# Channel order of the shifted copy in an eight-core convolution kernel

## The diff under test

The row of `shifted` that holds a channel is changed. Within each 32 channels, channel 8b+e (b from 0 to 3, e from 0 to 7) goes to row 4e+b. The offsets and the weights of the first layer are brought to that order by four small matmuls with a permutation matrix, into the PSUM of `slot1`; each row's start address in HBM is computed from its channel; the group statistics for those rows come from a matrix with permuted columns (`spread_mean`). Empty lines and some unchanged ones are cut.

```diff
--- before.py
+++ after.py
@@ -65,6 +65,11 @@
+QUADRANT, SPREAD = 32, 8
+SPREAD_STEP = QUADRANT // SPREAD
...
@@ -101,6 +106,8 @@
...
         group_mean = sb("group_mean", [P, C])
+        spread_mean = sb("spread_mean", [P, C])
+        spread = sb("spread", [P, C])
...
@@ -122,9 +129,13 @@
...
         offs = sb("offs", [P, 2], i32)
-        offs_f = sb("offs_f", [P, 2])
-        flat_shift = sb("flat_shift", [P, 1])
-        unmoved = sb("unmoved", [P, 1])
+        offs_f = sb("offs_f", [P, 2, 2])
+        flat_shift = sb("flat_shift", [P, 2])
+        unmoved = sb("unmoved", [P, 2])
+        row = sb("row", [P, 1], i32)
+        row_parts = sb("row_parts", [P, 3], i32)
+        row_channel = sb("row_channel", [P, 2])
...
@@ -139,6 +150,8 @@
...
+        spread_ready, spread_done = sem("spread_ready"), sem("spread_done")
...
@@ -361,7 +374,8 @@
...
-            nc.gpsimd.iota(start[:], [[CHUNK, CHUNKS]], base=HALO, channel_multiplier=PLANE).then_inc(starts_ready, 1)
+            nc.gpsimd.iota(row[:], [[0, 1]], base=0, channel_multiplier=1).then_inc(starts_ready, 1)
+            nc.gpsimd.iota(start[:], [[CHUNK, CHUNKS]], base=HALO, channel_multiplier=0).then_inc(starts_ready, 1)
...
@@ -479,35 +493,59 @@
             V = nc.vector
             V.memset(to_other[LOW, :], float(C * PLANE))
             V.memset(to_other[HIGH, :], -float(C * PLANE))
             V.memset(x1_sums[:, :, 1, SQUARES:], 0.0)
+            dve.wait_ge(starts_ready, 1)
+            V.tensor_scalar(row_parts[:, 0:1], row[:], SPREAD_STEP - 1, None, ALU.bitwise_and)
+            V.tensor_scalar(row_parts[:, 1:2], row[:], P - QUADRANT, None, ALU.bitwise_and)
+            then(V.tensor_scalar(row_parts[:, 2:3], row[:], QUADRANT - SPREAD_STEP, None, ALU.bitwise_and))
+            then(V.scalar_tensor_tensor(row_channel[:, 0:1], row_parts[:, 0:1], float(SPREAD), row_parts[:, 1:2],
+                                        ALU.mult, ALU.add))
+            then(V.scalar_tensor_tensor(row_channel[:, 1:2], row_parts[:, 2:3], 1 / SPREAD_STEP, row_channel[:, 0:1],
+                                        ALU.mult, ALU.add))
+            V.scalar_tensor_tensor(to_other[:], row_channel[:, 1:2], float(PLANE), to_other[:], ALU.mult, ALU.add)
+            def in_spread_order(t):
+                return t.rearrange("p (q b e) -> p q e b", q=C // QUADRANT, e=SPREAD)
+            def by_rows(t):
+                return t[:].rearrange("p (q e b) -> p q e b", q=C // QUADRANT, e=SPREAD)
+            dve.wait_ge(params_loaded, 32)
+            V.tensor_scalar(by_rows(spread), in_spread_order(params[:, IDENTITY:IDENTITY + P:HALVES]), 1.0, None, ALU.mult)
             dve.wait_ge(offsets_loaded, 32)
-            then(V.tensor_copy(offs_f[:], offs[:]))
-            then(V.scalar_tensor_tensor(flat_shift[:], offs_f[:, 0:1], float(W), offs_f[:, 1:2], ALU.mult, ALU.add))
+            V.tensor_copy(offs_f[:, 0, :], offs[:]).then_inc(spread_ready, 1)
+            V.tensor_scalar(identity[:], params[:, IDENTITY:IDENTITY + P:HALVES], 1.0, None, ALU.mult)
+            V.tensor_scalar(group_mean[:], params[:, SAME_GROUP:SAME_GROUP + P:HALVES], 1 / HALVES, None, ALU.mult)
+            V.tensor_scalar(by_rows(spread_mean), in_spread_order(params[:, SAME_GROUP:SAME_GROUP + P:HALVES]),
+                            1 / HALVES, None, ALU.mult)
+            V.tensor_scalar(group_share[:], params[:, SAME_GROUP:SAME_GROUP + P:HALVES], 1 / (HALVES * PLANE), None,
+                            ALU.mult).then_inc(matrices_ready, 1)
+            dve.wait_ge(spread_done, 1)
+            then(V.tensor_copy(offs_f[:, 1, :], slots[1][:, 1, 0:2]))
+            then(V.scalar_tensor_tensor(flat_shift[:], offs_f[:, :, 0], float(W), offs_f[:, :, 1], ALU.mult, ALU.add))
             then(V.tensor_scalar(unmoved[:], flat_shift[:], 0.0, None, ALU.is_equal))
-            then(V.scalar_tensor_tensor(gather_shift[:], unmoved[:], SKIPPED, flat_shift[:], ALU.mult, ALU.add))
+            then(V.scalar_tensor_tensor(gather_shift[:], unmoved[:, 1:2], SKIPPED, flat_shift[:, 1:2],
+                                        ALU.mult, ALU.add))
             then(V.tensor_tensor(gather_shift[:], gather_shift[:], to_other[:], ALU.add))
-            dve.wait_ge(starts_ready, 1)
+            dve.wait_ge(starts_ready, 2)
             for n in range(PAIRS):
                 V.tensor_scalar(index[:, n, :], start[:], gather_shift[:], float(n * HALVES * IMAGE),
                                 ALU.add, ALU.add).then_inc(index_ready, 1)
-            dve.wait_ge(params_loaded, 32)
-            V.tensor_scalar(identity[:], params[:, IDENTITY:IDENTITY + P:HALVES], 1.0, None, ALU.mult)
-            V.tensor_scalar(group_mean[:], params[:, SAME_GROUP:SAME_GROUP + P:HALVES], 1 / HALVES, None, ALU.mult)
-            V.tensor_scalar(group_share[:], params[:, SAME_GROUP:SAME_GROUP + P:HALVES], 1 / (HALVES * PLANE), None,
-                            ALU.mult).then_inc(matrices_ready, 1)
...
                     past, op = ((0.0, ALU.is_lt), (float(PAD - 1), ALU.is_gt))[side]
-                    V.tensor_scalar(row_mask[:, side, k:k + 1], offs_f[:, 0:1], float(k), past, ALU.add, op)
-                    V.tensor_scalar(col_mask[:, side, k:k + 1], offs_f[:, 1:2], float(k), past, ALU.add, op)
-            w0_rows = params[:, W0_ROW:W0_ROW + C]
-            then(V.tensor_scalar(w0_unmoved[:], w0_rows, unmoved[:], None, ALU.mult))
-            then(V.tensor_tensor(w0_moved[:], w0_rows, w0_unmoved[:], ALU.subtract))
+                    V.tensor_scalar(row_mask[:, side, k:k + 1], offs_f[:, 1, 0:1], float(k), past, ALU.add, op)
+                    V.tensor_scalar(col_mask[:, side, k:k + 1], offs_f[:, 1, 1:2], float(k), past, ALU.add, op)
+            V.tensor_scalar(w0_unmoved[:], params[:, W0_ROW:W0_ROW + C], unmoved[:, 0:1], None, ALU.mult)
+            w0_spread = slots[1][:, 0, 0:C]
+            then(V.tensor_scalar(w0_moved[:], w0_spread, unmoved[:, 1:2], None, ALU.mult))
+            then(V.tensor_tensor(w0_moved[:], w0_spread, w0_moved[:], ALU.subtract))
...
@@ -782,7 +820,7 @@
...
                 for rows, others in ((LOW, HIGH), (HIGH, LOW)):
-                    ins = nc.tensor.matmul(bank[others, SWAPPED_STATS:SWAPPED_STATS + 3], group_mean[rows, :],
+                    ins = nc.tensor.matmul(bank[others, SWAPPED_STATS:SWAPPED_STATS + 3], spread_mean[rows, :],
...
                 ins.then_inc(stats_ready, 1)
@@ -833,8 +871,15 @@
...
+            pe.wait_ge(spread_ready, 1)
+            pe.wait_ge(params_loaded, 32)
+            for rows in (LOW, HIGH):
+                nc.tensor.matmul(slots[1][rows, 0, 0:C], spread[rows, :], params[rows, W0_ROW:W0_ROW + C],
+                                 start=True, stop=True)
+                ins = nc.tensor.matmul(slots[1][rows, 1, 0:2], spread[rows, :], offs_f[rows, 0, :], start=True, stop=True)
+            ins.then_inc(spread_done, 1)
             pe.wait_ge(matrices_ready, 1)
-            pe.wait_ge(params_loaded, 32)
             for rows in (LOW, HIGH):
                 nc.tensor.matmul(stats_bank("stats", 0)[rows, GROUP_BIAS:GROUP_BIAS + 1], group_mean[rows, :], bias_in[rows, :],
                                  start=True, stop=True)
```

## The computation

```python
# layer 0
x_padded = jnp.pad(x, ((0, 0), (0, 0), (P, P), (P, P)))          # P = A_MAX = 3
h_idx = (P + offsets[:, 0])[:, None] + jnp.arange(h)[None, :]
w_idx = (P + offsets[:, 1])[:, None] + jnp.arange(w)[None, :]
sampled = x_padded[:, c_idx[:, None, None], h_idx[:, :, None], w_idx[:, None, :]]
out = jnp.einsum('bchw,co->bohw', sampled, weight) + bias[None, :, None, None]
...
x = x + _L0_conv_ref(_gn(x), L0_conv_weight, L0_conv_bias, L0_conv_offsets)   # _gn: 32 groups
# layer 1
x = x + _L1_conv_ref(_gn(x), L1_conv_weights)                    # einsum('oc,bchw->bohw')
```

```python
if 0 <= c < c_in / 2:
    ac = math.floor(2 * a_max / c_in * c)
else:
    ac = math.floor(2 * a_max - 2 * a_max / c_in * c)
angle = c * 2 * math.pi / t                                     # c_in = 64, a_max = 3, t = 8
dh = round(ac * math.cos(angle))
dw = round(ac * math.sin(angle))
```

## Baseline

| What | Value |
|---|---|
| time, median of 3 | 250.56 us (249.04 to 250.82) |
| the profiled execution, its time | 248.16 us |
| its span, slowest of 8 cores | 246.4 us (237.8 to 246.4) |
| TensorE busy (matmuls) | 163.0 us, 66% |
| VectorE busy | 159.4 us, 65% |
| ScalarE busy | 111.9 us, 45% |
| GpSimd busy | 41.6 us, 17% |
| bytes moved by DMA | 69.15 MB, mean 281 GB/s |
| chain that ended last, DMA | 40% |
| chain that ended last, TensorE | 33% |

### Profiler output for the unedited kernel

The page is one execution under the profiler, slowest core; times in us unless marked ns, Lnnn a source line. Parts: engine busy times, 40 slices in busy tenths (PEclk is TensorE's granted clock), DMA queues, the critical chain, the costliest instruction groups (busy, mean ns, idle before and its releaser), DMA issues.

```text
span 246.4 us, 3941 instructions; the slowest of 8 cores (237.8 to 246.4 us)
## 1 busy us (share of the span) xinstructions
PE 163.0 (66%) x1508; PEld 80.9 (33%) x1508; DVE 159.4 (65%) x388; ACT 111.9 (45%) x145; POOL 41.6 (17%) x48
## 2 busy tenths in 40 slices
PE   0030049997105668996999998575999999689200
PEld 0020025542002224341545643142646544236100
DVE  3978752747984269999738779936387787427300
ACT  2020001994700138577757795465144666546300
POOL 8933700000640011121110001611000000000000
PEclk9999999999955999999999999979799999899955
DMA  5999999994999997598999998999997468597996
GB/s 82 286 320 347 305 311 327 336 325 190 308 299 331 317 337 252 208 305 296 266 312 345 303 321 249 318 310 316 304 345 249 165 151 248 202 257 251 308 332 197
DMA packets 13267, 69.15 MB, mean 281 GB/s; under 512 B 3032, under 2 KB 3160, under 8 KB 13248
## 3 DMA queue, kind: packets, MB, share of 16 engines
q1 hardware_dynamic: 9056, 51.63, 66.2%
q0 software_dynamic: 4032, 17.27, 21.6%
q10 hardware_dynamic: 160, 0.00, 0.0%
HBM read 51.63 MB, written 25.69 MB: 314 GB/s over the span
## 4 chain that ended last, share of the span: by engine, by line
DMA 40%; PE 33%; DVE 8%; issue 4%; ACT 3%; SPq 2%; POOL 2%; another core or an unknown queue 1%; POOLq 0%
DMA shifted<-in_x,index 20%; DMA pairs<-in_x 14%; PE slot L748 10%; PE l_slot L723 10%; PE slot L703 9%; DMA out<-pairs 6%; DVE pairs L617 4%; DVE bn L515 2%; POOL shifted L381 2%; ACT pairs L408 2%; PE slot L723 2%; SPq L319 1%; ACT square_out L397 1%; PE l_slot L724 1%
## 5 line engine op out<-in xcount | busy, mean ns | idle before, releaser
L748 PE MATMUL slot<-pairs,w_plain 64*64 64x448 f32 x200 | 89.0, 573 | 8.2 <-DVE pairs L617 6.7
L749 PE MATMUL slot<-pairs,w_plain 64*64 64x448 f32 x200 | 89.1, 574 | 0.0
L703 PE MATMUL slot<-shifted,w_swapped 64*64 64x448 f32 x200 | 86.3, 556 | 3.1 <-remote 3.0
L704 PE MATMUL slot<-shifted,w_swapped 64*64 64x448 f32 x200 | 86.8, 558 | 0.0
L723 PE MATMUL l_slot<-pairs,w_scaled 64*64 64x448 f32 x200 | 79.1, 568 | 0.7 <-ACT pairs L408 0.7
L724 PE MATMUL l_slot<-pairs,w_scaled 64*64 64x448 f32 x200 | 79.0, 568 | 0.0
L515 DVE BATCH_NORM_STATS2 bn<-pairs 128x6 f32<-128x448 f32 x112 | 61.8, 612 | 5.7 <-DMA pairs<-in_x 5.7
L397 ACT ACTIVATE square_out<-pairs,shift_guess 128x1792 bf16<-128x1792 f32 (+1 forms) x32 | 51.2, 1599 | 25.2 <-DVE pairs L617 24.2
L617 DVE TENSOR_SCALAR_CACHE_REDUCE pairs<-slot,bias 128x896 f32<-128x896 f32 x39 | 44.7, 1145 | 26.0 <-PE slot L704 25.8
L381 POOL DMA_INDIRECT shifted<-in_x,index x28 | 28.0, 998 | 128.0 <-PE slot L704 58.2
L408 ACT ACTIVATE pairs<-l_slot,bias 128x896 f32<-128x896 f32 x39 | 37.8, 994 | 13.7 <-PE l_slot L724 13.7
(11 more groups left out here) (97 smaller groups left out, 163.5 us busy)
## 6 DMA issues: line engine op xcount, KB each, us to landing
pairs<-in_x SPq DMA_DIRECT2D x28, 896.0 KB, 17.0
out<-pairs SPq DMA_DIRECT2D x28, 448.0 KB, 6.6
out<-pairs SPq DMA_DIRECT2D x12, 896.0 KB, 7.4
out<-pairs SPq DMA_DIRECT2D x8, 224.0 KB, 4.8
shifted<-in_x,index POOLq DMA_INDIRECT x28, 24.4
params<-in_parameters SPq DMA_DIRECT2D x2, 119.5 KB, 3.5
offs<-in_offsets ACTq DMA_DIRECT2D x2, 0.5 KB, 2.6
```

What stands on the lines that cost most here:

```text
L703: nc.tensor.matmul(into[HIGH, :], weight[LOW, :], piece[LOW, :], start=False, stop=True)
L704: ins = nc.tensor.matmul(into[LOW, :], weight[HIGH, :], piece[HIGH, :], start=False, stop=True)
L748: nc.tensor.matmul(into[LOW, :], weight[LOW, :], piece[LOW, :], start=True, stop=False)
L749: ins = nc.tensor.matmul(into[HIGH, :], weight[HIGH, :], piece[HIGH, :], start=True, stop=False)
```

## Measured

Change in run time: -3.4%.

| | before | after |
|---|---|---|
| time, median of 4 | 249.8 us (248.84 to 250.82) | 243.61 us (240.76 to 245.35) |
| profiled execution, its time | 248.16 us | 240.76 us |
| its span, slowest core | 246.4 us | 239.0 us |

The kernel became faster: the ratio after to before is 0.966, with a 95% interval of 0.957 to 0.975, which is 8.5 us (249.8 x 0.034; by the interval 6.2 to 10.8 us). All ratios, and the times in the table of the experiments (241.3 us for the kernel after), leave out slow executions (one half of the chip behind the other at a lower granted clock, or the whole over 1.5% above the kernel's fastest), and the spans in that table are medians over the cores that were granted more than 0.87 of the clock.

The account below looks back on a forecast made before the run. DMA was taken to bound the kernel where the change acts: 250.6 us, less 9 on two gathers, plus 1 for the prologue, made 242.6 us. It predicted 242.0 us, between 232 and 250.

Parts of the forecast that it names:

- The terms of the forecast: Whole kernel: 250.6 us, less 9 us on two gathers, plus 1 us for the new prologue, is 242.6 us.
- those blocks of four rows: Gathers: each engine assumed to move four rows and four more 32 rows on; fullest engine from eight rows to six.
- The bound of 20 us: Busiest DMA engine: packets fall from 242 us to 222 us, so 20 us at most can be won.
- The two gathers on the chain: First and second pair's gathers, 24.75 and 25.26 us: a quarter off gives 12.5 us, of which 9 us counted.
- The prologue: Kernel start: TensorE round trip and some 12 small VectorE operations delay the index by 3 us, costing 1 us.
- The strongest way to the other side: Whole kernel: HBM at 314 GB/s limits, packets only stretch, prologue and collisions cost 2 us, 252.5 us; no separate chance given.

## Looking back

### Why the prediction was right, and which of its terms were mis-sized

The forecast was 242.0 us (232 to 250); measured were 243.6 us. The gain was forecast as 8.6 us (250.6 to 242.0); by the ratio of 0.966 it is 8.5 us, with 6.2 to 10.8 us as its 95% interval. The terms of the forecast add up to 242.6 us, and the other 0.6 us has no term, so the agreement to 0.1 us is partly luck.

**The cause.** The main cause of the gain is the uneven share of moved channels among the sixteen DMA engines. Channels 0 to 10 and 54 to 63 are not moved, and before the change the channels stood in the rows in order. An engine has rows 4k to 4k+3 and 32+4k to 32+4k+3 of a half, so four engines had eight rows to move and eight had four. The gather's semaphore rises in sixteen steps, read as one from each engine when it is done, and the steps fall into the groups that the rows per engine predict. In the first pair's last gather the last engine finished 15.4 us behind the first; after the change, with five or six rows each, 6.6 us. Two orders that leave the fullest engine at eight rows, the old one (0.997 times the time before) and one with neighbours some 32 rows apart (1.003), had none of the gain. Two other orders with at most six rows, one of them with neighbouring channels side by side, had all of it: the median core spans were 236.9 and 236.7 us, where the kernel before had 243.6 and 243.3 us beside them. With all rows gathered, so that every order gives eight rows to each engine, the new order took 260.7 us and the old one 258.9 us (median core spans 255.6 and 255.1 us). The steps tell which engines are late; whether the engine itself or something on the way to its rows is slow, no run tells apart.

**The mapping.** The prediction assumed those blocks of four rows. This was right: the sixteen steps fell into groups of ten, two and four before, and of four, two and ten in the two other even orders, as counting the moved rows of each block predicts.

**What waits for the last engine.** The prediction named the chain, but not the wait that makes the first gather dear. Layer 0 of the first pair needs the whole gather; and SyncE does not issue the third pair's loads until the first pair's last gather has landed. On every core of every profile these loads went out within 0.1 us of the last step, at 58.5 us before the change and at 52.8 us after it. Until then the engines that were through had nothing to move: from 52 to 59 us the mean busy share of the sixteen was 0.69 to 0.84 on all cores of the three kernels in which four engines had eight rows and eight had four, and 0.98 to 1.02 on all cores of the other five. No run released these loads earlier, so it is not shown how much of the gain hangs on this wait, or whether an earlier release alone would have brought it in the old order.

**The bound of 20 us.** The prediction reckoned the fullest engine's packets as 242 us before and 222 us after, and took the difference as the most that could be won. As a bound it held, and 8.5 us of it came. As an account of what sets the time it is too simple: with all rows gathered in the old order, every engine had about 241.5 us of packets and the kernel took 258.9 us; the kernel before, in which by the same reckoning only four engines had as much, took 247.5 us beside it.

**The two gathers on the chain.** The prediction took a quarter off the 50 us that the first and the second pair's gather had on the chain, 12.5 us, and counted 9 of it, as a part of the second is hidden. That sum is within the interval of the gain, but its division was wrong. Median times of the last step of each pair's last gather:

| | pair 0 | pair 1 | pair 2 | pair 3 | end of span, median core |
|---|---|---|---|---|---|
| before, us | 58.0 | 101.8 | 134.5 | 189.7 | 243.8 |
| after, us | 53.1 | 96.6 | 129.4 | 185.5 | 237.8 |
| earlier by, us | 4.9 | 5.2 | 5.1 | 4.2 | 6.0 |

Most was won in the first pair (pair 0): 4.9 of the 6.0 us. The second pair's gather did shrink on the chain (25.26 to 22.24 us, 12% and not 25%), but of its own it added 0.3 us to the lead. In the two other even orders the first pair brought 5.6 and 5.0 us, the second added 1.8 and 1.3 us, and the span ended 6.8 and 7.3 us earlier. The later columns are uncertain by about 2 us: the two kernels with the new prologue and the old shares ended 2.2 and 0.7 us before the kernel before. In pair 2 the chunks' gathers are released one by one as TensorE has read the buffers, and the steps were only 4.9 us apart before (3.4 us after), so there was little to level. This last is read from the traces and was not tried by itself. The slowest of the eight cores, which is what the time measures, gained more than the median core (8.5 us by the ratio, against 6.0 us); why is not shown.

**The prologue.** Forecast were a delay of the index of 3 us and a cost of 1 us. The index came 1.8 us later (10.5 instead of 8.7 us), and the first gather still went out only at 22.96 instead of 22.34 us, behind the loads it waits for. With the new prologue and the old order the kernel took 0.997 times the time before (0.989 to 1.005), so a cost of 1 us is within the noise, and none is shown.

**The strongest way to the other side.** It was that HBM, at 314 GB/s, is the shared limit and packets only stretch. They stretched by under 1% (218 us per engine in place of 216). The 314 GB/s also was a misreading: that figure of the page counts the skipped rows as read, for it stands at the same 51.63 MB read when all rows are gathered. By its packets the kernel before moved 281 GB/s, the kernel after 289, and the one that gathers all rows 301, so 281 was not the most that could be moved. Bytes do have a price, though: 8.4 MB more cost 11 us when all rows were gathered.

### What to carry to other kernels

When a gather or a masked transfer skips some rows, count the rows that are left on each DMA engine, not only the bytes: a transfer lands when the fullest engine has done its share. A permutation that levels the shares is worth what the transfer waits at its end, and only where something waits for it; here that was above all the first of four gathers, whose last step released both the end of a layer and the next loads. So look also at what the kernel's own waits hold back until a transfer has landed in full. A skipped row whose engine has time to spare costs less than its bytes suggest, but not nothing.

### What the runs showed of the hardware

- A mean DMA share of 0.94 over 31 us can hide that four engines set the pace: the sixteen steps of the semaphore were 15.4 us apart, and from 55 to 59 us, when the gather landed, the share was 0.70. Over the same 31 us the mean rose to 1.00 when the shares were level.
- A row that is skipped for being out of bounds still has a packet: 4032 packets of the gather's queue both with 17.27 MB and with 25.69 MB; packets under 512 B were 3032 with 21 of 64 channels skipped, and 1856 with none (28 x 42 = 1176 fewer). The profile's count of bytes read from HBM, 51.63 MB, is the same in both.
- From the groups of steps, each further moved row in all seven chunks put off an engine's last step by an estimated 3.4 us ((57.0 - 43.3) / 4, the mean of the four engines with eight rows against that of the eight with four), while loads shared the engine.
